# Layer 1's experts with gate and up weights held in the array and token columns streamed past them

### What does this kernel compute?

```python
g = jnp.einsum('th,ehi->tei', x, w_gate)
u = jnp.einsum('th,ehi->tei', x, w_up)
eo = jnp.einsum('tei,eih->teh', jax.nn.silu(g) * u, w_down)
cw = (jax.nn.one_hot(topidx, E, dtype=x.dtype) * tw[..., None]).sum(1)
routed = jnp.einsum('te,teh->th', cw, eo)
...
ag = jnp.einsum('th,lhi->tli', x, anchor_w_gate)
au = jnp.einsum('th,lhi->tli', x, anchor_w_up)
ao = jnp.einsum('tli,lih->tlh', jax.nn.silu(ag) * au, anchor_w_down)
...
out = routed + shared + ANCHOR_ALPHA * anchor
```

### What was edited?

Gate and up swap operands: the expert's weights are held in the array, 128 columns at a time, and `XT` is streamed, so that the gated product comes out with the expert's width on the partitions and goes to the down product as it is. The transposing on TensorE and the copy to `AT` go. The weights to be held are first copied by ScalarE from `W1` or `WA` to `SS_`, two slots, one tile ahead (`gate_copy`). For an anchor, gate and up stand together in one set of 128 held columns. The matching of expert numbers is done for four tiles at once (`matches1`); the rows are loaded into eight slots that lie where `H2T` was, instead of seven. The tables are read into registers four entries at a time (`Numbers`), and `TE` is laid out in the order of the tiles.

```diff
+NB1 = 8
+BATCH = 4
...
+        h2f = H2T[:, :, :].rearrange("p c n -> p (c n)")
+        RX = h2f[:, 0:NB1 * ROW].rearrange("p (s n) -> p s n", s=NB1)
+        MEQ = h2f[:, 2304:2304 + 8 * BATCH].rearrange("p (j k) -> p j k", k=8)
+        MDW = h2f[:, 2368:2368 + 16 * BATCH].rearrange("p (j c k) -> p j c k", c=2, k=8)
+        MS = h2f[:, 2432:2432 + 4 * BATCH].rearrange("p (b j c) -> p b j c", b=2, c=2)
+        ACA = h2f[:, 2560:2944].rearrange("p (s n) -> p s n", s=3)
...
+        class Numbers:
+            def __init__(self, engine, table, routed_most, anchor_most):
+                self.engine, self.table, self.most, self.had = engine, table, (routed_most, anchor_most), {}
+            def of(self, i):
+                o = ORDER[i]
+                kind, first, size = (0, 0, T1) if o < T1 else (1, T1, TA)
+                b = (o - first) // 4
+                if (kind, b) not in self.had:
+                    at = first + 4 * b
+                    self.had.pop((kind, b - 2), None)
+                    self.had[kind, b] = nc.values_load_multi_w_load_instructions(
+                        self.table[0:1, at:min(at + 4, first + size)], engines=[self.engine], min_val=0,
+                        max_val=self.most[kind], skip_runtime_bounds_check_because="the table holds minima with this bound",
+                        bass_reorder=False)[1]
+                return self.had[kind, b][(o - first) % 4]
...
-            regs = {}
+            who, regs = Numbers(mybir.EngineType.PE, TI, R1 - 1, NA - 1), {}
             for i in range(NTL + 3):
                 if i < NTL:
-                    regs[i] = e.value_load(TI[0:1, ORDER[i]:ORDER[i] + 1], min_val=0, max_val=(R1 if ORDER[i] < T1 else NA) - 1)
-                    turn_rows(E0 + i)
+                    regs[i] = who.of(i)
+                    w.wait_ge(*landed(i))
+                    if i > 1:
+                        w.wait_ge("d_xt", E0 + i - 1)
+                    tr2(e, PS[:, i % 2, 0:256], RX[:, i % NB1, 0:D]).then_inc(S["s_ta"], 1)
                 if 0 <= i - 1 < NTL:
                     j, wd = i - 1, width(i - 1)
                     w.wait_ge("d_xt", E0 + j + 1)
-                    if ORDER[j] < T1:
-                        w.wait_ge(f"w1_{min(ORDER[j] // 4, 7)}", 16)
-                    else:
-                        w.wait_ge("wa", 16 * 16)
+                    w.wait_ge("a_gu", j + 1)
                     if j > 1:
                         w.wait_ge("d_ac", E0 + j - 1)
-                    src = W1 if ORDER[j] < T1 else WA
-                    for k in range(2):
-                        x = e.matmul(PS[:, 2 + j % 2, 0:2 * wd], XT[:, j % 3, k, :],
-                                     src[:, bass.ds(regs[j], 1), k * 2 * wd:(k + 1) * 2 * wd].rearrange("p a n -> p (a n)"),
-                                     start=(k == 0), stop=(k == 1))
+                    for o in range(2 if routed(j) else 1):
+                        x = mm(e, PS[:, 2 + j % 2, o * P:o * P + P],
+                               [(SS_[:, j % 2, 2 * wd * k + o * P:2 * wd * k + o * P + P], XT[:, j % 3, k, :]) for k in range(2)])
                     x.then_inc(S["s_g"], 1)
-                if 0 <= i - 2 < NTL:
-                    j, wd = i - 2, width(i - 2)
+                if 0 <= i - 3 < NTL:
+                    j = i - 3
                     w.wait_ge("d_ac", E0 + j + 1)
                     if j > 1:
-                        w.wait_ge("a_at", j - 1)
-                    e.transpose(PS[0:wd, 6 + j % 2, 0:P], AC[:, j % 2, 0:wd], ident).then_inc(S["s_t2"], 1)
-                if 0 <= i - 3 < NTL:
-                    j = i - 3
-                    w.wait_ge("a_at", j + 1)
-                    if j > 1:
                         w.wait_ge("a_yt", E0 + j - 1)
-                    if ORDER[j] >= T1:
+                    if not routed(j):
                         w.wait_ge("p_at", 1)
-                    left, src = (AT, W1[:, bass.ds(regs[j], 1), 512:768]) if ORDER[j] < T1 else (ATA, WD[:, bass.ds(regs[j], 1), :])
-                    e.matmul(PS[:, 4 + j % 2, 0:256], left[:, j % 2, :], src.rearrange("p a n -> p (a n)"),
+                    left, src = (AC, W1[:, bass.ds(regs[j], 1), 512:768]) if routed(j) else (ACA, WD[:, bass.ds(regs[j], 1), :])
+                    e.matmul(PS[:, 4 + j % 2, 0:256], left[:, j % 3, :], src.rearrange("p a n -> p (a n)"),
                              start=True, stop=True).then_inc(S["s_y"], 1)
+                    del regs[j]
...
-                r = e.value_load(TU[0:1, ORDER[i]:ORDER[i] + 1], min_val=0, max_val=DUM_A)
+                r = units.of(i)
+                if i == 0:
+                    w.wait_ge("s_gu", 16 + 4)
...
-                w.wait_ge("s_ta", E0 + max(0, i - NBX + 1))
-                w.wait_ge("d_wc", E0 + max(0, i - NBX + 1))
-                g = E0 + i
-                e.dma_start(BXS[g % NBX], buf1t[bass.ds(r, 1), :, :].rearrange("a p r -> (a p) r")).then_inc(
-                    S[f"bx{g % NBX}"], 16)
+                if i >= NB1:
+                    w.wait_ge("s_ta", E0 + i - NB1 + 1)
+                    w.wait_ge("d_m", (i - NB1) // BATCH + 1)
+                e.dma_start(RX[:, i % NB1, :], buf1t[bass.ds(r, 1), :, :].rearrange("a p r -> (a p) r")).then_inc(
+                    S[arrival(i % NB1)], 16)
...
+                if i < E0:
+                    w.wait_ge("d_wc", i + 1)
+                    weight = WC[:, j % 8:j % 8 + 1]
+                else:
+                    w.wait_ge("d_m", j // BATCH + 1)
+                    weight = MS[:, j // BATCH % 2, j % BATCH, 1:2]
...
+            who = Numbers(mybir.EngineType.Activation, TI, R1 - 1, NA - 1)
+            def gate_copy(j):
+                src = (W1 if routed(j) else WA)[:, bass.ds(who.of(j), 1), 0:4 * width(j)]
+                w.wait_ge(*group_of(j))
+                e.copy(SS_[:, j % 2, 0:4 * width(j)], src.rearrange("p a n -> p (a n)")).then_inc(S["a_gu"], 1)
+            gate_copy(0)
             for i in range(NTL + 3):
                 if 22 <= i < 46 and i % 3 == 1:
                     wa_load((i - 22) // 3)
                 if 10 <= i < 42 and i % 4 == 0:
                     pad(R1 + 8 + (i - 12) // 4)
                 if 0 <= i - 1 < NTL:
-                    j, wd = i - 1, width(i - 1)
+                    j = i - 1
                     w.wait_ge("s_g", E0 + j + 1)
                     if j > 1:
                         w.wait_ge("d_ac", E0 + j - 1)
-                    e.activation(SL[:, j % 2, 0:wd], PS[:, 2 + j % 2, 0:wd], ACT.Silu).then_inc(S["a_sl"], 1)
-                if 0 <= i - 2 < NTL:
-                    j, wd = i - 2, width(i - 2)
-                    w.wait_ge("s_t2", j + 1)
-                    if j > 1:
-                        w.wait_ge("s_y", E0 + j - 1)
-                    e.copy((AT if ORDER[j] < T1 else ATA)[0:wd, j % 2, :], PS[0:wd, 6 + j % 2, 0:P]).then_inc(S["a_at"], 1)
+                    if routed(j):
+                        e.activation(SL[:, j % 2, :], PS[:, 2 + j % 2, 0:P], ACT.Silu).then_inc(S["a_sl"], 1)
+                    else:
+                        e.activation(SL[64:P, j % 2, :], PS[0:64, 2 + j % 2, 0:P], ACT.Silu).then_inc(S["a_sl"], 1)
                 if 0 <= i - 3 < NTL:
                     yt_out(E0 + i - 3)
+                if i + 1 < NTL:
+                    gate_copy(i + 1)
...
+                e.tensor_copy(TU[:, :], m[:, NTL:2 * NTL]).then_inc(*dv.up())
+                e.tensor_copy(TE[:, 0:AHEAD], m[:, 0:AHEAD]).then_inc(*dv.up())
+                e.tensor_copy(inner[:, :, 0:EVERY], m[:, AHEAD:AHEAD + mixed * EVERY].rearrange("p (n k) -> p n k", k=EVERY)).then_inc(
+                    *dv.up())
+                e.tensor_scalar(inner[:, :, EVERY], m[:, T1:T1 + mixed], float(R1), None, ALU.add).then_inc(*dv.up())
+                if rest:
+                    e.tensor_copy(TE[:, end:end + rest], m[:, T1 - rest:T1]).then_inc(*dv.up())
+                e.tensor_scalar(TE[:, end + rest:NTL], m[:, T1 + mixed:NTL], float(R1), None, ALU.add).then_inc(S["d_tab"], 1)
...
+            def matches1(i):
+                n, b = min(BATCH, NTL - i), i // BATCH
+                for k in range(i, i + n):
+                    w.wait_ge(*landed(k))
+                rows = RX[:, i % NB1:i % NB1 + n, :]
+                e.tensor_tensor(MEQ[:, 0:n, :], rows[:, :, 256:264], TE[:, i:i + n].unsqueeze(2).broadcast_to([P, n, 8]),
+                                ALU.is_equal).then_inc(*dv.up())
+                w.wait_ge("dv", dv.n)
+                e.tensor_tensor(MDW[:, 0:n, :, :], rows[:, :, 264:280].rearrange("p j (c k) -> p j c k", c=2),
+                                MEQ[:, 0:n, :].unsqueeze(2).broadcast_to([P, n, 2, 8]), ALU.mult).then_inc(*dv.up())
+                if b > 1:
+                    w.wait_ge("a_yt", E0 + BATCH * (b - 1))
+                w.wait_ge("dv", dv.n)
+                e.tensor_reduce(MS[:, b % 2, 0:n, :], MDW[:, 0:n, :, :], AX.X, ALU.add).then_inc(*dv.up())
```

(68 more changed lines are left out.)

### What did one profiled run look like?

The page is one execution under the profiler, slowest core; times in us unless marked ns, Lnnn a source line. Parts: engine busy times, 40 slices in busy tenths (PEclk is TensorE's granted clock), DMA queues, the critical chain, the costliest instruction groups (busy, mean ns, idle before and its releaser), DMA issues. The chain is left out here.

```text
span 964.9 us, 23162 instructions
## 1 busy us (share of the span) xinstructions
PE 836.6 (87%) x6360; PEld 647.7 (67%) x6360; DVE 651.0 (67%) x3241; ACT 488.5 (51%) x1602; POOL 535.3 (55%) x519
## 2 busy tenths in 40 slices
PE   5798888868899999988999998687999999999850
PEld 3566666654588789555777776554878888888630
DVE  3678888654255555365899999784666666666597
ACT  3677777753033343336766665310555555555520
POOL 1006666777357777596046656673555666666630
PEclk9899999888999999998999999878999999999965
DMA  9964421107799997662012242897589555555596
GB/s 319 344 216 174 175 75 61 44 21 260 239 281 318 316 307 125 108 205 91 2 67 92 91 151 91 337 371 251 167 264 293 172 157 155 164 159 140 156 414 235
DMA packets 114144, 183.47 MB, mean 190 GB/s; under 512 B 18631, under 2 KB 88345, under 8 KB 112994
## 3 DMA queue, kind: packets, MB, share of 16 engines
q1 hardware_dynamic: 76770, 122.60, 38.8%
q0 software_dynamic: 28512, 48.80, 17.8%
q10 hardware_dynamic: 8736, 10.60, 3.3%
HBM read 106.38 MB, written 90.86 MB: 204 GB/s over the span
## 5 line engine op out<-in xcount | busy, mean ns | idle before, releaser
L1020 POOL DMA_INDIRECT buf<-R,RI x240 | 236.1, 984 | 217.5 <-PE PS L505 148.2
L799 PE MATMUL PS<-R,XT 128*128 x632 | 153.9, 367 | 10.8 <-DVE XT L1636 10.8
L1636 DVE COPY XT<-PS 128x256 f32<-128x256 f32 x222 | 94.0, 423 | 39.4 <-PE PS L330 36.7
L325 PE MATMUL PS<-R 128*128 128x256 f32 (+2 forms) x352 | 108.4, 437 | 12.5 <-DMA R<-in_ctxT 10.4
L799 PEld LDWEIGHTS PS<-R,XT 128*128 128x128 f32 x632 | 105.4, 195 | 19.3 <-issue 12.3
L1343 ACT ACTIVATE SL<-PS 128x128 f32<-128x128 f32 (+1 forms) x158 | 42.1, 267 | 114.9 <-PE PS L799 98.6
L1165 ACT ACTIVATE R<-R,MX 128x120 f32<-128x120 f32 x256 | 80.1, 388 | 32.4 <-DVE MX L1458 32.3
L325 PEld LDWEIGHTS PS<-R 128*128 128x128 f32 (+1 forms) x352 | 63.4, 198 | 41.8 <-issue 33.2
L1165 ACT ACTIVATE R<-PS,MX 128x120 f32<-128x120 f32 x256 | 71.5, 367 | 37.7 <-DVE MX L1458 37.7
L1032 POOL DMA_INDIRECT yb<-YT,DI x65 | 63.4, 975 | 45.5 <-DVE DI L1626 42.8
L1032 POOL DMA_INDIRECT yb<-AS_,DI x62 | 60.3, 973 | 39.7 <-DVE DI L1626 38.5
(11 more groups left out here) (218 smaller groups left out, 1924.8 us busy)
## 6 DMA issues: line engine op xcount, KB each, us to landing
R<-in_ew SPq DMA_DIRECT2D x64, 384.0 KB, 5.9
BX<-buf SPq DMA_DIRECT2D x128, 140.0 KB
R<-buf SPq DMA_DIRECT2D x94, 140.0 KB
R<-in_w SPq DMA_DIRECT2D x8, 1536.0 KB, 13.4
R<-yb SPq DMA_DIRECT2D x8, 1536.0 KB, 19.1
buf<-Z SPq DMA_DIRECT2D x8, 1120.0 KB, 13.7
yb<-Z SPq DMA_DIRECT2D x17, 512.0 KB, 3.4
R<-yb SPq DMA_DIRECT2D x16, 512.0 KB, 3.5
```

The source lines that it names most:

```text
L325: m = e.matmul(out_, left, right, start=(i == 0), stop=(i == len(pairs) - 1))
L799: x = e.matmul(PS[:, 2 + j % 2, 0:2 * wd], XT[:, j % 3, k, :], src[:, bass.ds(regs[j], 1), k * 2 * wd:(k + 1) * 2 * wd].rearrange("p a n - ...
L1020: e.indirect_dma_start(out=(buf1 if l else buf0)[:, :], out_offset=bass.IndirectOffsetOnAxis(ap=RI[:, n % 6, k:k + 1].bitcast(U32), axis=0 ...
L1636: e.tensor_copy(XT[:, j % 3, :, :], two(PS[:, j % 2, 0:256])).then_inc(S["d_xt"], 1)
```

### How long did it take before?

| | before |
|---|---|
| median of three runs | 962.26 us |
| profiled execution, its own time | 966.65 us |
| span in the trace | 964.9 us |
| busy: PE / DVE / ACT / POOL | 87% / 67% / 51% / 55% |
| stretch 740 to 780 us: PE, DVE, ACT, POOL busy of 40 us | 40.00, 26.47, 22.66, 25.01 |
| stretch 860 to 900 us: the same | 40.00, 26.81, 22.92, 26.30 |
| granted TensorE clock, 740 to 900 us | 1.00 |
| DMA share, 700 to 720 us / 860 to 900 us | 0.87 / 0.48 |
| first / last start of the gated product (line 1926) | 671.7 / 934.2 us |
| first load back of the routed results lands | 917.4 us |

### What did the forecast say?

The prediction took TensorE to bound the steady part of layer 1's expert stage. From 962.3 us it took 15.3 (tiles) and 1.5 (end) and added 2.5 (start), about 948; it predicted 948.5 us, range 941 to 960.

### Did it help?

New time over old: 0.9969, so close to no change.

The changed kernel takes 960.27 us (median of 42 runs, 958.43 to 963.28), the kernel before 962.66 us (median of 42 runs, 958.99 to 968.14). The ratio is 0.9969 with a 95% interval of 0.9959 to 0.998: 2.4 us less by the medians and 3.0 by the ratio, clear of noise and small.

What follows compares the result with a forecast made beforehand.

Steps and rivals of the forecast that it cites:

- 15.3 us gained on 146 tiles: Expert stage of layer 1, tiles up to the last routed one (146 of 158): 0.105 us less TensorE time each.
- That TensorE paces the tiles and that leaving out one transposing pays: Steady tiles: TensorE busy all 40 us; dropping AC's 0.11 us transposing, eight passes at 0.87 to 0.90, nets 0.10 to 0.11.
- fits, barely: ScalarE in each tile: silu 0.27, result 0.475 and copy about 0.58 make 1.33 us of about 1.52.
- That the late first copy costs 2.5 us at the start: Stage start: after ScalarE's DMA issues, a weight copy of about 0.58 us and the first product delay the first silu.
- The clock was low, as forecast: Stage start: the first product runs partly at a low clock, included in the 2.5 us lost.
- That matching in fours gives 1.5 us at the end: End of the stage: matching in fours frees VectorE beside the additions of returned results, about 1.5 us, only an estimate.
- That four landed rows needed at once may stall the tiles where DMA is busy: Where DMA is at 0.87: matching in fours needs the fourth tile's rows early and may stall; no size given.
- The slow outcome, ScalarE pacing all tiles at 1.73 us: Tiles: waits and register reads add 0.4 us to ScalarE's 1.33, against TensorE's 1.63; about 978 us; slower kernel 0.11.

### Why was the prediction wrong?

The forecast was 948.5 us, from a sum of 15.3 us gained on 146 tiles, 1.5 us gained at the end and 2.5 us lost at the start. Measured were 960.27 us against 962.66, a ratio of 0.9969: the direction was right, the size about a fifth of the forecast, and the time 0.3 us above the range of 941 to 960 us.

The main cause: holding the weights and streaming the tokens does free TensorE, but it makes ScalarE, which copies the weights, TensorE's supplier, and ScalarE is late. Both halves are measured. With the copies left out from the third tile on, and TensorE's work unchanged, the tiles 5 to 145 took 207.9 us, against 222.4 in the kernel before and 214.3 in the changed one, and the kernel took 953.68 us (ratio 0.9911, 0.9877 to 0.9945), inside the range. So TensorE alone would have gained 14.5 us, and the lateness took back 6.4, or 4.4 to 6.4 over the four traces that have it. The start took back 2.3 more and the end 2.4.

Put against the forecast, the stage gained 3.4 us in the traces and not 14.3. Of the 10.9 us between, the tiles are 7.2 (8.1 gained for 15.3) and the end 3.9 (2.4 lost for 1.5 gained); the start was 0.2 better than forecast.

- **That TensorE paces the tiles and that leaving out one transposing pays: right for TensorE's own time, the size slightly too large.** The forecast was 0.10 to 0.11 us a tile. It put the eight passes at 0.87 to 0.90 us, and with 0.90 the 0.11 us of the transposing would have left 0.08, so the net was stated narrower than its own terms. A routed tile went from 1.63 to 1.545 us, 0.08 less, since eight passes over 128 columns take 0.89 us and not the 0.87 that four over 256 took. The 14.5 us without copies contain 1.8 us of stalls of the kernel before that also went (tiles 12 to 42 took 50.61 us there, 30 times 1.627 is 48.8); that they bring the sum so near to the forecast's 15.3 is luck.
- **That ScalarE's load "fits, barely": this is the step that failed.** It was argued from a mean, 1.33 us of work in a tile of 1.52. The work does fit the mean: a routed tile takes 0.28 + 0.47 + 0.62 = 1.37 us of ScalarE, which was busy for 32.91 of 40 us. But a supplier has to be on time at each tile. Over tiles 12 to 42 ScalarE also issues DMAs, 24 in all, and there the tiles took 3.3 us more than 30 times 1.545 (1.45 to 3.3 over four traces); with these issues moved to SyncE the excess was 0.2 us. And an anchor tile occupies TensorE for only 1.10 us, less than ScalarE's 1.37 with the routed copy for the next tile, so that copy is late: the next eight passes take 1.00 us, and 0.89 without the copies. From tile 42 to 145 the copies cost 3.1 us, about 2.1 of it behind the 19 anchor tiles.
- **That the late first copy costs 2.5 us at the start: right, the size in part by luck.** From ScalarE's last DMA issue to tile 5 it was 9.30 us instead of 6.99, but 8.55 to 9.82 over five traces that have the late copy. The first silu itself came 3.3 us later than before, and 1.0 us of that was made up by tile 5. The clock was low, as forecast: TensorE stood idle for 4.19 us ahead of the first product, the granted clock was 0.50 from 664 to 674 us, the lower of its two levels (1.2 GHz), and the first eight passes took 1.84 us (670.01 to 671.85) where they take 0.89 at a granted clock of 1.00. With two copies put ahead of the last eight issues it was 5.81, and the kernel took 955.65 us (ratio 0.9926, 0.9903 to 0.995).
- **That matching in fours gives 1.5 us at the end: right in kind, too large, and outweighed by a cost that the forecast had at nothing.** With the swap of operands undone and the matching kept, the end from the first addition on took 46.60 us, 0.9 less than before. With the swap it took 49.20. The swap puts an anchor's gate and up on different partitions, so VectorE's product reads partitions 64 to 127 between instructions that read from 0, and the six additions with anchors between them took 18.54 us instead of 16.03. With the product's operands at partition 0 and the same shape they took 16.34. The other 0.3 us go with the shape, 64 partitions by 128 columns instead of 128 by 64, whose step to the next addition took 0.19 us instead of 0.13.
- **That four landed rows needed at once may stall the tiles where DMA is busy: not so.** Without the copies no stall was left there: TensorE was busy for 45.00 of 45 us at a DMA share of 0.90.
- **The slow outcome, ScalarE pacing all tiles at 1.73 us: not so.** From tile 42 on it is late behind every anchor tile, but between them it catches up, and four fifths of the tiles run at TensorE's pace.

The Trainium skill, "VectorE: DVE Perf Modes", section "Two Vector instructions with no wait between them", says that a Vector instruction whose operand starts in another group of 32 partitions than the last one read from the same memory starts only when all earlier ones have finished. The trace agrees: the product started 0.46 us after a copy of 0.42 us, and 0.33 us after it once both read from partition 0. The next copy out of TensorE's result memory also fits, 0.45 us after the instruction in front instead of 0.35, since the product was the last to read that memory. No run rules out that it is the result on other partitions than the operands that costs the time.

What stays open: most of 1.0 us of what the copies cost between tiles 42 and 145 beside the anchor tiles, and 0.7 us between tile 145 and the first addition, where the kernel without copies took 1.0 us less, but those with copies differ among themselves by 0.6. Both early copies and moved issues together were not run.

### What carries over to other kernels?

When work is moved to an idle engine, ask whose supplier it becomes: a mean load that fits says nothing if the same engine issues DMAs or if some tiles are shorter than others. Take the DMA issues off the supplying engine (here 1.3 to 3.1 us of the tiles), and start the supply before its long run of issues (here 3.5 us of the start); more slots, to supply further ahead, would be the third means and were not tried. When a gain is sought in one stage, cut both traces at the same events, since 2.6 us of these two spans' difference lay ahead of the stage, and take more than one trace of a stretch: four that ran the same 30 tiles differed by 1.9 us.

### What did the runs show of the hardware?

- On VectorE, an instruction that reads from partition 64 and writes from 0, between ones that read from 0, cost more than its own duration: the step into it grew by 0.13 us, the step out of it by 0.13, and the step into the next copy by 0.10, together 0.36 us for each anchor tile where VectorE is the bound.
- Twelve DMA issues of zero rows held ScalarE for 13.6 us, 1.1 us each, and single ones in its tile loop took 0.3 to 1.2 us. For an engine that feeds TensorE, 24 of them cost the tiles 1.3 to 3.1 us.
- Eight float32 passes over 128 columns with a weight load each took 0.89 us, four over 256 took 0.87: shorter passes with twice the loads cost TensorE 2%, at a granted clock of 1.00.
